# A two-layer graph network on one core: split 125-row transfers, a start without the node table, weights issued by GpSimd

## The chip, the cores and the metric

The kernel runs on one core of one Trainium2 chip. The core has TensorE (PE in the profile), VectorE (DVE), ScalarE (ACT), GpSimd (POOL), SyncE (SP, which only waits and issues transfers) and 16 DMA engines. The metric is device time in microseconds of one execution; lower is better. Before the change three executions took 832.0, 832.99 and 834.91 us, so the median is 832.99 us.

## The reference

A graph has 625 nodes (256 features each) and 20625 edges, sorted by destination. Two message-passing layers follow each other; all of it is float32.

```
# layer 0
e    = relu(edge_attr_256 @ We1 + be1) @ We2 + be2
msg  = relu(x[src] + e)
agg  = segment_sum(msg, dst)
x1   = layernorm(x + relu(((1+eps)*x + agg) @ Wn1 + bn1) @ Wn2 + bn2)
# layer 1
ei   = concat(x1[src], edge_attr_64)
msg  = sigmoid(ei @ Wg + bg) * (relu(ei @ W1 + b1) @ W2 + b2)
out  = layernorm(x1 + layernorm(x1 + segment_sum(msg, dst)) * gamma + beta)
```

## The kernel before, in words

Edges are worked in 41 blocks of 512 (four tiles of 128; the last block has two). Each engine runs its own program in a fixed written order, and semaphores join them. The order of the work is written by hand: `run_steps` calls a `step` function for each block, blocks 5 and on in a hardware loop of pairs where the engine uses one.

Layer 0, for block b. float32 products are made from parts: a value v is split into a rounded part ("hi") and a remainder ("lo"), and three matmuls hi*hi, lo*hi, hi*lo replace one.

- SP loads the edge features into `raw` (L259). ACT rounds them into `xh` (L421, `hi`), GpSimd subtracts and gives `xl` (L366, `lo`). These are two buffers, so block b+2 uses the buffer of block b.
- PE multiplies by We1 (`h_mm`, L582: four chunks of six matmuls). ACT evacuates each chunk twice (L450 `hh`, L453 `hf`, with bias and relu), DVE subtracts (`hl`, L934). `hf` has two buffers, so ACT's third chunk waits until DVE has done the first.
- PE multiplies by We2 (`z_mm`, L598: 48 matmuls).
- GpSimd fetches the four tiles of `x[src] + be2` by four indirect transfers out of `xtab`, a table in DRAM (`gather`, L357). DVE adds it to the product (`m0`, L943), ACT applies relu (L459), DVE splits the message in three bf16 parts (`rest0` L951, `low0` L957).
- PE multiplies these by a one-hot matrix of a window of 32 nodes (`scatter`, L566), and DVE adds the window to `acc` (L920).
- GpSimd also makes the remainder of the small edge features (`attr_lo`, L373), which SP stores for layer 1.

PE's order in step b is `h_mm(b)`, `z_mm(b-1)`, `scatter(b-2)`. GpSimd's is `gather(b)`, `lo(b+2)`, `attr_lo(b)`. DVE's is the second half of block b-2's split, `hl` of block b, `m0`, `rest0`, `low0` of block b-1. These names with a block in brackets are used below; `low0(0, 1)` is the second half of block 0.

At the start there is more. The table `xtab` must be made: SP loads `xn` (all of x, 125 rows) and `be2b` (be2 in every row), DVE adds them in five instructions (L872), SP writes the sum to `xtab` (L304). GpSimd waits for that write before its first gather (L394). DVE also computes whether every block fits into one window (L852 to L868), PE sums this over the partitions (L725), DVE makes a flag (L875), and every engine reads the flag and branches to the common or to the general case (`outside`). PE reads it (L728) after the first block's `h_mm`, which is written apart from the loop (L711 to L726); keep-warm matmuls (L708) come ahead of it. All weights of later use (W2, W1, Wg, Wn1, Wn2, xT, the biases) are issued by SP at L309 to L324, ahead of the loop.

Nodes are tiled 5 x 125. Behind layer 0, the products of x1 with W1 and Wg are written to the table `ptab` in DRAM, one transfer of 125 rows for each of five tiles (L335), and layer 1's gathers read from it (GpSimd waits for all five). At the end five transfers of 125 rows write `out` (L340), in the order `OUT_ORDER`, as DVE and ACT finish the tiles.

Of the kernel before, what the change touches and what calls it, by code (L numbers as in the profile page):

```python
# [32 lines left out]
P = 128  # L33
# [4 lines left out]
HEAD = HEAD_TILES * NP  # L38
HEAD_BLOCK = 33
# [20 lines left out]
WARM_START, WARM_DRAIN, WARM_EDGE = 15, 12, 40  # L60
# [38 lines left out]
def gnn_two_layers(nc, x, xT, src, dst, dst_first, efT, eaT, We1, be1, We2, be2, Wn1, bn1, Wn2, bn2, eps,  # L99
                   W1, b1, W2, b2, Wg, bg, gamma, beta, out):  # L100
    with ExitStack() as ctx:
# [105 lines left out]
        s_xtab, s_ptab, s_out = sem("s_xtab"), sem("s_ptab"), sem("s_out")  # L207
        pool_const, dve_const = sem("pool_const"), sem("dve_const")
        hi_w, lo_w = sem("hi_w"), sem("lo_w")
        xb2_ready, prep, base_ps, off_ps, flag_ready = sem("xb2_ready"), sem("prep"), sem("base_ps"), sem("off_ps"), sem("flag_ready")  # L210
# [43 lines left out]
        def _(sp):  # L254
# [55 lines left out]
            for h in range(2):  # L310
                for g, w in enumerate((W1, Wg)):
                    sp.dma_start(wp_raw[h * DE:(h + 1) * DE, g * D:(g + 1) * D], w[D:D + DE, :]).then_inc(s_wp, 16)
            for n in range(2):
                sp.dma_start(b2b[:, n, :], b2.partition_broadcast(P)).then_inc(s_b2, 16)
            for g, w in enumerate((W1, Wg)):
                sp.dma_start(wx[:, :, g * D:(g + 1) * D], rows(w[0:D, :], D)).then_inc(s_nodew, 16)
            sp.dma_start(wn1[:, :, :], rows(Wn1, HID)).then_inc(s_nodew, 16)
            sp.dma_start(wn2[:, :, :], rows(Wn2, D)).then_inc(s_nodew, 16)
            sp.dma_start(hT[:, :, :], rows(xT, NODES)).then_inc(s_nodew, 16)
            sp.dma_start(bn2b[:, :], bn2.partition_broadcast(NP)).then_inc(s_nodew, 16)  # L320
            sp.dma_start(bpb[:, 0:D], b1.partition_broadcast(NP)).then_inc(s_nodew, 16)
            sp.dma_start(bpb[:, D:2 * D], bg.partition_broadcast(NP)).then_inc(s_nodew, 16)
            sp.dma_start(gamma_b[:, :], gamma.partition_broadcast(P)).then_inc(s_nodew, 16)
            sp.dma_start(beta_b[:, :], beta.partition_broadcast(P)).then_inc(s_nodew, 16)  # L324
# [16 lines left out]
            sp.wait_ge(s_out, 16 * NT)  # L341


        @block.gpsimd
        def _(pool):
            pool.dma_start(first_i[:, :], dst_first).then_inc(s_idx, 16)
            pool.dma_start(dst_i[:, :], dst).then_inc(s_idx, 16)
# [27 lines left out]

            def step0(b, half, q):
# [5 lines left out]
            pool.wait_ge(L[0]["lo_done"], 1)  # L382
            lo(1, 1)
# [8 lines left out]

            pool.wait_ge(s_src, 16)
            pool.wait_ge(s_xtab, 16)  # L394
# [10 lines left out]
            pool.wait_ge(s_ptab, 16 * NT)  # L405
            gather(1, 0, ptab, 2 * D)
            for b in range(1, NBLK):
                gather(1, b, ptab, 2 * D)


        @block.scalar
        def _(act):
# [17 lines left out]

            hi(0, 0, 0)
# [3 lines left out]
            act.dma_start(be1c[:, :], be1).then_inc(s_small, 16)  # L435
            act.dma_start(bn1c[:, :], bn1).then_inc(s_small, 16)
            act.dma_start(epsp1[:, :], eps.partition_broadcast(P)).then_inc(s_small, 16)
# [59 lines left out]
            nc.scalar.activation(table_in[:, :], ln_eps[0:1, :], ACT.Sigmoid)  # L497

# [48 lines left out]
        def _(pe):  # L547
# [161 lines left out]

            pe.wait_ge(prep, 1)  # L710
            keep_warm(WARM_START)  # L711

            pe.wait_ge(hi_w, 1)
            pe.wait_ge(lo_w, 1)
            h_mm(0, 0, chunks=(0,))

            pe.wait_ge(prep, 2)
            nc.tensor.matmul(bank[6][:, 0:NBLK], ones1[0:1, :], first_f[0:1, :], start=True, stop=True).then_inc(base_ps, 1)
            h_mm(0, 0, chunks=(1,))
            pe.wait_ge(hi_w, 2)  # L720
            pe.wait_ge(lo_w, 2)
            h_mm(0, 0, chunks=(2,))

            pe.wait_ge(prep, 11)
# [108 lines left out]
        def _(dve):  # L833
# [37 lines left out]
            for t in range(NT):  # L871
                nc.vector.tensor_tensor(xb2[:, t, :], xn[:, t, :], be2b[0:NP, :], ALU.add).then_inc(xb2_ready, 1)  # L872
# [227 lines left out]
            for m in range(KH):  # L1100
                hl_chunk(0, 0, m)
# [171 lines left out]
```

## Time and profile before

| | |
|---|---|
| median of three executions | 832.99 us |
| the profiled execution's own time | 833.9 us |
| its span in the trace | 832.1 us |
| PE busy | 790.1 us (95%) |
| DVE busy | 638.2 us (77%) |
| POOL busy | 503.7 us (61%) |
| ACT busy | 461.0 us (55%) |
| moved by DMA | 120.16 MB |

The span is what the trace covers; the execution's own time is 1.8 us longer. A busy share tells only which engine has most to do. Where time can be won or lost is told by PE's idle stretches and by what ended each of them, and by the chain of waits, which follows the work back from the last instruction.

### The profile page before, as it was taken

How to read it: one execution, taken by the hardware profiler on the slowest of the kernel's cores; microseconds unless marked ns; L12 is line 12 of the kernel's file. 1: busy time of each engine (PE TensorE's matmuls, PEld its weight loads, DVE VectorE, ACT ScalarE, POOL GpSimd, SP SyncE). 2: the span in 40 equal slices, each digit the busy share in tenths (PEclk: the TensorE clock that was granted, in tenths of full speed). 3: DMA queues.
4: the chain of work that ended last, by engine and by line, in shares of the span. 5: the costliest groups of instructions: out<-in, count | busy, mean ns of one | idle time of the engine just before them, and what ended most of it. 6: DMA issues, size and time to landing. Idle time of an engine off the chain costs nothing.

```text
span 832.1 us, 19750 instructions
## 1 busy us (share of the span) xinstructions
PE 790.1 (95%) x6908; PEld 721.9 (87%) x6908; DVE 638.2 (77%) x965; ACT 461.0 (55%) x721; POOL 503.7 (61%) x417
## 2 busy tenths in 40 slices
PE   6899999999999999999999999879999999999991
PEld 5789899989998999899988898669999999899990
DVE  5398776777677767776776666349999999999995
ACT  4377665666566566656665553225555555555541
POOL 3577766676667666766674641266777766677710
PEclk9999999999999999999999999999999999999996
DMA  4884433443444344334433222176776676666621
GB/s 155 259 233 144 129 108 111 139 120 102 124 139 117 104 126 139 113 99 135 139 117 94 62 82 75 48 205 201 212 215 201 205 211 203 192 205 214 209 59 33
DMA packets 63705, 120.16 MB, mean 144 GB/s; under 512 B 9979, under 2 KB 31589, under 8 KB 63670
## 3 DMA queue, kind: packets, MB, share of 16 engines
q0 software_dynamic: 20864, 63.89, 27.1%
q1 hardware_dynamic: 42374, 55.82, 21.3%
q8 instruction: 20, 0.33, 0.2%
q14 instruction: 15, 0.12, 0.0%
q10 hardware_dynamic: 432, 0.00, 0.0%
HBM read 106.50 MB, written 13.18 MB: 144 GB/s over the span
## 4 chain that ended last, share of the span: by engine, by line
PE 85%; DMA 5%; DVE 4%; issue 3%; POOL 1%; SPq 0%; ACT 0%; DVEq 0%; ACTq 0%; POOLq 0%
PE bank L598 26%; PE bank L582 13%; PE u_banks L582 12%; PE bank L790 12%; PE bank L566 6%; PE bank L758 4%; PE u_banks L777 3%; PE bank L760 2%; PE bank L762 2%; PE u_banks L778 2%; DMA xg<-ptab,src_all 2%; POOL xg L357 1%; DMA be2b<-in_be 1%; DMA xtab<-yn 1%; DMA xg<-xtab,src_all 1%
## 5 line engine op out<-in xcount | busy, mean ns | idle before, releaser
L357 POOL DMA_INDIRECT xg<-ptab,src_all x162 | 178.7, 1103 | 81.4 <-issue 41.6
L357 POOL DMA_INDIRECT xg<-xtab,src_all x162 | 177.3, 1094 | 55.5 <-issue 39.0
L598 PE MATMUL bank<-we_h,hh 128*128 128x256 f32 x648 | 182.5, 282 | 0.3 <-DVE mf_gate L943 0.3
L598 PE MATMUL bank<-we_h,hl 128*128 128x256 f32 x648 | 181.1, 280 | 0.0
L598 PE MATMUL bank<-we_l,hh 128*128 128x256 f32 x648 | 180.7, 279 | 0.0
L366 POOL TENSOR_TENSOR xl<-raw,xh 128x1024 fp32r<-128x1024 f32 (+1 forms) x40 | 94.6, 2364 | 120.7 <-ACT xh L421 120.7
L934 DVE TENSOR_TENSOR hl<-hf,hh 128x512 fp32r<-128x512 f32 (+1 forms) x164 | 115.4, 708 | 57.6 <-ACT hf L453 57.3
L459 ACT ACTIVATE mf_gate<-mf_gate 128x512 f32<-128x512 f32 x81 | 51.2, 632 | 138.8 <-DVE mf_gate L943 138.5
L598 PEld LDWEIGHTS bank<-we_h,hh 128*128 128x128 f32 x648 | 121.3, 187 | 2.8 <-issue 1.4
L598 PEld LDWEIGHTS bank<-we_l,hh 128*128 128x128 f32 x648 | 121.8, 188 | 2.0 <-issue 0.7
L598 PEld LDWEIGHTS bank<-we_h,hl 128*128 128x128 f32 x648 | 121.6, 188 | 0.0
L957 DVE TENSOR_TENSOR low<-rf 128x512 bf16<-128x512 f32 x81 | 106.7, 1317 | 0.1
L943 DVE TENSOR_TENSOR mf_gate<-bank,xg 128x512 f32<-128x512 f32 x81 | 56.0, 691 | 55.3 <-PE bank L598 53.3
L511 ACT ACTIVATE hh<-bank 128x512 fp32r<-128x512 f32 (+1 forms) x82 | 48.7, 594 | 79.5 <-PE bank L762 79.5
L951 DVE TENSOR_TENSOR rf<-mf_gate 128x512 f32<-128x512 f32 x81 | 69.3, 856 | 28.6 <-ACT mf_gate L459 28.6
L790 PE MATMUL bank<-w_h,hh 128*128 128x256 f32 x324 | 90.1, 278 | 0.5 <-ACT bank L520 0.5
L790 PE MATMUL bank<-w_h,hl 128*128 128x256 f32 x324 | 90.0, 278 | 0.0
L790 PE MATMUL bank<-w_l,hh 128*128 128x256 f32 x324 | 90.0, 278 | 0.0
L582 PE MATMUL bank<-xh,we_h 128*128 128x512 f32 (+1 forms) x164 | 67.9, 414 | 8.6 <-issue 3.5
L450 ACT ACTIVATE hh<-bank,be1c 128x512 fp32r<-128x512 f32 (+1 forms) x82 | 56.0, 682 | 36.0 <-PE bank L582 33.5
L520 ACT ACTIVATE bank<-b2b 128x512 f32<-128x512 f32 x81 | 48.7, 602 | 39.4 <-DVE mf_gate L1158 35.2
L582 PE MATMUL bank<-xl,we_h 128*128 128x512 f32 (+1 forms) x164 | 64.3, 392 | 0.0
(146 smaller groups left out, 2052.9 us busy)
## 6 DMA issues: line engine op xcount, KB each, us to landing
raw<-in_efT SPq DMA_DIRECT2D x40, 512.0 KB, 3.9
eparts<-ex SPq DMA_DIRECT2D x80, 128.0 KB
xh<-eparts SPq DMA_DIRECT2D x40, 256.0 KB
er<-in_eaT SPq DMA_DIRECT2D x80, 64.0 KB
xg<-xtab,src_all POOLq DMA_INDIRECT x162
xg<-ptab,src_all POOLq DMA_INDIRECT x162
wn<-in_Wn SPq DMA_DIRECT2D x2, 512.0 KB
ptab<-mf_gate SPq DMA_DIRECT2D x4, 250.0 KB
```

The lines of the kernel that those rows point to most:

```text
L357: nc.gpsimd.indirect_dma_start(xg[:, q, t, 0:width], None, table, bass.IndirectOffsetOnAxis(ap=src_all[:, b * TPB + t:b * TPB + t + 1].bit ...
L366: nc.gpsimd.tensor_tensor(xl[:, q, :, 0:e], raw[:, q, :, 0:e], xh[:, q, :, 0:e].bitcast(F32), ALU.subtract).then_inc(L[0]["lo_done"], 1)
L450: nc.scalar.activation(hh[:, q, m, 0:e], bank[m][:, 0:e], ACT.Relu, bias=be1c[:, m:m + 1])
L459: nc.scalar.activation(mf[:, q, tiles, :], mf[:, q, tiles, :], ACT.Relu).then_inc(L[0]["relu_done"], 1)
L566: mm = nc.tensor.matmul(sums_at(k, u)[:, f * WIN:(f + 1) * WIN], part, onehot[:, u, t, :], start=(t == 0 and n == 0), stop=(t == tiles_of( ...
L582: mm = nc.tensor.matmul(bank[m][:, 0:e], we1[w][:, k, m * P:(m + 1) * P], v[:, q, k, 0:e], start=(n == 0), stop=(n == len(passes) - 1))
L598: mm = nc.tensor.matmul(bank[4 + c][:, (t % 2) * D:(t % 2 + 1) * D], v[:, q, k, t * P:(t + 1) * P], we2[w][:, k, :], start=(n == 0), stop= ...
L790: mm = nc.tensor.matmul(bank[4 + c][:, (t % 2) * D:(t % 2 + 1) * D], lhs, rhs, start=False, stop=(n == len(passes) - 1), skip_group_check= ...
L934: nc.vector.tensor_tensor(hl[:, q, m, 0:e], hf[:, m % 2, 0:e], hh[:, q, m, 0:e].bitcast(F32), ALU.subtract).then_inc(L[0]["hl_done"], 1)
L943: nc.vector.tensor_tensor(mf[:, q, 2 * c:2 * c + 2, :], bank[4 + c][:, :].rearrange("p (t d) -> p t d", t=2), xg[:, q, 2 * c:2 * c + 2, 0: ...
L951: nc.vector.tensor_tensor(rf[:, q, tiles, :], m, upper(m), ALU.subtract).then_inc(L[0]["rest_done"], 1)
L957: nc.vector.tensor_tensor(low[:, q, tiles, :], rf[:, q, tiles, :], upper(rf[:, q, tiles, :]), ALU.subtract).then_inc(L[0]["mp2_done"], 1)
```

## The change

1. Transfers of 125 rows between SBUF and DRAM are cut in two, rows 0 to 111 and rows 112 to 124 (`ROW_PARTS`): `xn`, `xtab`, the `ptab` writes and the `out` writes. The small part of the last `ptab` tile is issued by ACT, the small parts of `out` by GpSimd.
2. Blocks 0 and 1 gather straight from x in DRAM, and GpSimd then adds be2 in SBUF (`bias_rows`, one instruction of 128x1024 elements for each block); `m0` of these two blocks waits for it (`biased`). From block 2 on gathers use `xtab` as before. DVE's five adds that make the table move behind `hl(0)`.
3. The later weights are issued by GpSimd, in its steps 4 to 10 (`weights`), no longer by SP ahead of the loop. ACT issues `first_i`, `dst_i` and its three small loads ahead of its first activation. GpSimd's constants (iota, ident, zero) come ahead of `lo(1)`.
4. The first block's `h_mm` runs by passes: all four chunks hi*hi first, then lo*hi and hi*lo chunk by chunk (`first_pass`). There is one keep-warm matmul less.

```diff
+ROW_PARTS = (slice(0, NP // 16 * 16), slice(NP // 16 * 16, NP))
-WARM_START, WARM_DRAIN, WARM_EDGE = 15, 12, 40
+WARM_START, WARM_DRAIN, WARM_EDGE = 14, 12, 40
+DIRECT = 2
...
-            sp.dma_start(xn[:, :, :], x.rearrange("(t p) d -> p t d", p=NP)).then_inc(s_x, 16)
-            sp.dma_start(be2b[:, :], be2.partition_broadcast(P)).then_inc(s_x, 16)
-
-            sp.wait_ge(xb2_ready, NT)
-            sp.dma_start(xtab.rearrange("(t p) d -> p t d", p=NP), xb2[:, :, :]).then_inc(s_xtab, 16)
             load0(2, 1, 0)
+            sp.dma_start(be2b[:, :], be2.partition_broadcast(P)).then_inc(s_be2, 16)
             load0(3, 1, 1)
+            for part in ROW_PARTS:
+                sp.dma_start(xn[part, :, :], x.rearrange("(t p) d -> p t d", p=NP)[part, :, :]).then_inc(s_x, 16)
             load_attr(0, 0, 0)
             load_attr(1, 0, 1)
-            sp.dma_start(w2_raw[:, :, :], rows(W2, D)).then_inc(s_w2, 16)
...
+            sp.wait_ge(xb2_ready, NT)
+            for part in ROW_PARTS:
+                sp.dma_start(xtab.rearrange("(t p) d -> p t d", p=NP)[part, :, :], xb2[part, :, :]).then_inc(s_xtab, 16)
...
-                sp.dma_start(ptab[t * NP:(t + 1) * NP, :], pt_head[:, t, :] if t < HEAD_TILES else pt_last).then_inc(s_ptab, 16)
+                p_rows = ptab[t * NP:(t + 1) * NP, :]
+                for part in ROW_PARTS[0:2 if t < HEAD_TILES else 1]:
+                    sp.dma_start(p_rows[part, :], pt_head[part, t, :] if t < HEAD_TILES else pt_last[part, :]).then_inc(s_ptab, 16)
...
-                sp.dma_start(out[t * NP:(t + 1) * NP, :], yn[:, t, :]).then_inc(s_out, 16)
+                sp.dma_start(out[t * NP:(t + 1) * NP, :][ROW_PARTS[0], :], yn[ROW_PARTS[0], t, :]).then_inc(s_out, 16)
...
+            def bias_rows(b, q):
+
+                pool.wait_ge(gathered[0][q], all_gathered(b, b // 2))
+                rows_in = xg[:, q, :, 0:D]
+                nc.gpsimd.tensor_tensor(rows_in, rows_in, be2b[:, :].rearrange("p (o d) -> p o d", o=1).broadcast_to([P, TPB, D]),
+                                        ALU.add).then_inc(biased, 1)
+
             def step0(b, half, q):
-                gather(0, b, xtab, D)
-                if not isinstance(b, int) or b + 2 < NBLK:
+                if b == DIRECT:
+                    pool.wait_ge(s_xtab, 32)
+                gather(0, b, x if b < DIRECT else xtab, D)
+                if b + 2 < NBLK:
                     lo(b + 2, q)
+                if b == 0:
+                    pool.wait_ge(s_be2, 16)
+                if b < DIRECT:
+                    bias_rows(b, q)
                 attr_lo(b, q)
+                weights(b)
...
             pool.wait_ge(s_src, 16)
-            pool.wait_ge(s_xtab, 16)
...
+            for g, t in OUT_ORDER:
+                pool.wait_ge(res_done[g], t - FIN_GROUPS[g][0] + 1)
+                pool.dma_start(out[t * NP:(t + 1) * NP, :][ROW_PARTS[1], :], yn[ROW_PARTS[1], t, :]).then_inc(s_out_rest, 16)
...
+            act.wait_ge(p_done, NT)
+            act.dma_start(ptab[HEAD:NODES, :][ROW_PARTS[1], :], pt_last[ROW_PARTS[1], :]).then_inc(s_ptab, 16)
...
+            def first_pass(m, x_part, w_part):
+
+                v = (xh, xl)[x_part]
+                for k in range(KD):
+                    mm = nc.tensor.matmul(bank[m][:, 0:BLK], we1[w_part][:, k, m * P:(m + 1) * P], v[:, 0, k, :],
+                                          start=(x_part + w_part + k == 0), stop=(x_part == 1 and k == KD - 1), skip_group_check=True)
+                return mm
...
+            pe.wait_ge(L[0]["hi_done"], 1)
+            for m in range(KH):
+                pe.wait_ge(hi_w, m // 2 + 1)
+                first_pass(m, 0, 0)
...
-            dve.wait_ge(s_x, 32)
-            for t in range(NT):
-                nc.vector.tensor_tensor(xb2[:, t, :], xn[:, t, :], be2b[0:NP, :], ALU.add).then_inc(xb2_ready, 1)
...
             for m in range(KH):
                 hl_chunk(0, 0, m)
+            dve.wait_ge(s_be2, 16)
+            dve.wait_ge(s_x, 32)
+            for t in range(NT):
+                nc.vector.tensor_tensor(xb2[:, t, :], xn[:, t, :], be2b[0:NP, :], ALU.add).then_inc(xb2_ready, 1)
```

GpSimd's order at the start of the program, before (`xl` is made by `lo`, `xg` filled by a gather, `ex` made by `attr_lo`):

```order
L346 DMA first_i<-in_dst_first 1x41
L347 DMA dst_i<-in_dst 128x162
L348 DMA src_all<-in_src 128x162
...
L366 TENSOR_TENSOR xl<-raw,xh 128x1024
L385 IOTA iota 128x640
...
L391 MEMSET acc 128x1312
L357 DMA xg<-xtab,src_all 128x256 x4
L366 TENSOR_TENSOR xl<-raw,xh 128x1024
L373 TENSOR_TENSOR ex<-er,ex 128x256
```

The same stretch of GpSimd's program after the change, up to the gather of block 1:

```order
L337 DMA src_all<-in_src 128x162
...
L411 IOTA iota 128x640
...
L417 MEMSET acc 128x1312
L355 TENSOR_TENSOR xl<-raw,xh 128x1024
L346 DMA xg<-in_x,src_all 128x256 x4
L355 TENSOR_TENSOR xl<-raw,xh 128x1024
L395 TENSOR_TENSOR xg<-xg,be2b 128x4x256
L362 TENSOR_TENSOR ex<-er,ex 128x256
L346 DMA xg<-in_x,src_all 128x256 x4
```

The constants moved ahead of the first `xl`, the gather reads x in place of the table, and an add of 128x4x256 stands between `xl` of block 2 and `ex` of block 0; block 1 has one too.

DVE's order from the end of the window check to the second block's `hl`, before (`yn` holds the sum for the table, `off_i` is the flag, `hl` the remainder of a chunk):

```order
L868 TENSOR_TENSOR off<-off,low_count 1x1
L872 TENSOR_TENSOR yn<-xn,be2b 125x256 x5
L875 TENSOR_SCALAR off_i<-bank 1x1
L877 TENSOR_TENSOR we_l<-w_raws,we_h 128x1024
L934 TENSOR_TENSOR hl<-hf,hh 128x512 x4
L1103 TENSOR_SCALAR epsp<-epsp 128x1
```

And DVE's order there after the change:

```order
L910 TENSOR_TENSOR off<-off,low_count 1x1
L913 TENSOR_SCALAR off_i<-bank 1x1
L915 TENSOR_TENSOR we_l<-w_raws,we_h 128x1024
L972 TENSOR_TENSOR hl<-hf,hh 128x512 x4
L1145 TENSOR_TENSOR yn<-xn,be2b 125x256 x5
L1147 TENSOR_SCALAR epsp<-epsp 128x1
```

The five adds stand no longer ahead of the flag and of `hl(0)`, but behind them and ahead of `hl(1)`.

PE's order in the first block after the change (before, each chunk had its six matmuls together, with L718 behind the first and L725 behind the third):

```order
L748 MATMUL bank<-xh,we_h 128x512 x4
L748 MATMUL u_banks<-xh,we_h 128x512 x4
L748 MATMUL bank<-xh,we_l 128x512 x2
L748 MATMUL bank<-xl,we_h 128x512 x2
L761 MATMUL bank<-first_f,ones 128x41
...
L768 MATMUL bank<-off,ones_f 128x1
L748 MATMUL u_banks<-xh,we_l 128x512 x2
L748 MATMUL u_banks<-xl,we_h 128x512 x2
```

Eight matmuls that need neither `xl` nor `we_l` now come first; only four stand behind the product for the flag.

## Rows read from the trace of the kernel before

**Rows 1.** Chain of waits, 0 to 86 us: start, length, what.

```profile
4.42 11.66 DMA be2b<-in_be
...
17.96 8.85 DMA xtab<-yn
...
31.49 8.55 DMA xg<-xtab,src_all
...
47.90 0.77 PE bank L566 x24
48.67 2.84 PE bank L582 x12
...
54.23 5.65 PE bank L598 x48
...
84.09 1.91 PE bank L582 x8
```

**Rows 2.** Timeline of PE: start, length, instruction, idle before and its end.

```profile
13.96 0.38 PE L725 MATMUL bank<-off,ones_f 128*128 128x1 f32 x2 [1.01 <-DVE off L868]
19.18 0.49 PE L582 MATMUL bank<-xh,we_h 128*128 128x512 f32 x1 [3.36 <-issue]
34.91 0.47 PE L582 MATMUL bank<-xh,we_h 128*128 128x512 f32 x1 [2.79 <-POOL xl L366]
```

**Rows 3.** Timeline of DVE at the start.

```profile
10.77 2.41 DVE L865 TENSOR_TENSOR clamp<-clamp,dst_r 128x162 f32<-128x162 f32 x1
...
17.85 0.14 DVE L875 TENSOR_SCALAR off_i<-bank 1x1 int32<-1x1 f32 x1
17.92 1.20 DVE L877 TENSOR_TENSOR we_l<-w_raws,we_h 128x1024 fp32r<-128x1024 f32 x1
...
32.14 3.27 DVE L934 TENSOR_TENSOR hl<-hf,hh 128x512 fp32r<-128x512 f32 x1 [9.75 <-ACT hf L453]
```

**Rows 4.** Timeline of GpSimd (POOL), start and step 4.

```profile
1.97 0.64 POOL L347 DMA_DIRECT2D dst_i<-in_dst  x1
...
10.58 2.41 POOL L366 TENSOR_TENSOR xl<-raw,xh 128x1024 fp32r<-128x1024 f32 x1 [7.43 <-ACT xh L421]
...
34.76 1.24 POOL L373 TENSOR_TENSOR ex<-er,ex 128x256 fp32r<-128x256 f32 x1
...
72.41 2.40 POOL L366 TENSOR_TENSOR xl<-raw,xh 128x1024 fp32r<-128x1024 f32 x1 [1.22 <-ACT xh L421]
```

**Rows 5.** Timeline of ACT and of its queue (ACTq) at the start.

```profile
0.75 1.28 ACT L421 ACT_TABLE_LOAD   x1 [0.75 <-PEq L1266]
4.92 1.06 ACT L421 ACTIVATE xh<-raw 128x1024 fp32r<-128x1024 f32 x1 [2.88 <-DMA raw<-in_efT]
...
7.68 0.45 ACTq L436 DMA_DIRECT2D bn1c<-in_bn  x1
```

**Rows 6.** Busy time by engine; last columns PE clock, DMA share, GB/s.

```profile
20.00:21.00 1.00, 1.00 (x4) 0.81 (x3) 0.85 (x2) 1.00 (x3) 0.00 (x0) 0.50 0.33 112
...
536.00:537.00 1.00, 1.00 (x11) 1.00 (x10) 0.00 (x0) 0.00 (x0) 0.00 (x0) 1.00 0.32 117
...
826.00:827.00 1.00, 0.00 (x0) 0.00 (x0) 0.00 (x0) 0.00 (x0) 0.00 (x0) 0.50 0.33 105
```

**Rows 7.** Chain of waits at layer 1's start.

```profile
534.81 3.95 DMA ptab<-xg
```

**Rows 8.** Timelines of GpSimd and PE at layer 1's start.

```profile
540.29 0.95 POOL L357 DMA_INDIRECT xg<-ptab,src_all  x1 [0.30 <-issue]
...
546.47 0.66 PE L758 MATMUL bank<-ident,xg 128*128 128x128 f32 x4 [2.07 <-DMA xg<-ptab,src_all]
```

**Rows 9.** SP's timeline at the end.

```profile
823.36 2.28 SPq L340 DMA_DIRECT2D out<-yn  x5
```

**Rows 10.** Waits of SP's queue: total us, times, longest.

```profile
SPq L101 <- DMA out<-yn: 6.1, 1, 6.1
```

**Rows 11.** DMA issues: KB, us from issue to landing.

```profile
first_i<-in_dst_first POOLq DMA_DIRECT2D x1, 0.2 KB, 3.8
```

More of the change, by code:

```diff
@@ L374, in attr_lo, with weights @@
                                         ALU.subtract).then_inc(e_lo, 1)
+            def weights(b):
+                if b == 4:
+                    pool.dma_start(w2_raw[:, :, :], rows(W2, D)).then_inc(s_w2, 16)
+                    for h in range(2):
+                        for g, w in enumerate((W1, Wg)):
+                            pool.dma_start(wp_raw[h * DE:(h + 1) * DE, g * D:(g + 1) * D], w[D:D + DE, :]).then_inc(s_wp, 16)
+                elif b == 5:
+                    for n in range(2):
+                        pool.dma_start(b2b[:, n, :], b2.partition_broadcast(P)).then_inc(s_b2, 16)
+                    pool.dma_start(hT[:, :, :], rows(xT, NODES)).then_inc(s_nodew, 16)
+                elif b == 6:
+                    for g, w in enumerate((W1, Wg)):
+                        pool.dma_start(wx[:, :, g * D:(g + 1) * D], rows(w[0:D, :], D)).then_inc(s_nodew, 16)
+                elif b == 7:
+                    pool.dma_start(wn1[:, :, :], rows(Wn1, HID)).then_inc(s_nodew, 16)
+                elif b == 8:
+                    pool.dma_start(wn2[:, :, :], rows(Wn2, D)).then_inc(s_nodew, 16)
+                elif b == 9:
+                    pool.dma_start(bn2b[:, :], bn2.partition_broadcast(NP)).then_inc(s_nodew, 16)
+                    pool.dma_start(bpb[:, 0:D], b1.partition_broadcast(NP)).then_inc(s_nodew, 16)
+                    pool.dma_start(bpb[:, D:2 * D], bg.partition_broadcast(NP)).then_inc(s_nodew, 16)
+                elif b == 10:
+                    pool.dma_start(gamma_b[:, :], gamma.partition_broadcast(P)).then_inc(s_nodew, 16)
+                    pool.dma_start(beta_b[:, :], beta.partition_broadcast(P)).then_inc(s_nodew, 16)
@@ L429, in attr_hi @@
                 nc.scalar.activation(ex[:, q, 0, 0:w], er[:, q, 0:w], ACT.Copy).then_inc(e_hi, 1)
+            act.dma_start(first_i[:, :], dst_first).then_inc(s_idx, 16)
+            act.dma_start(dst_i[:, :], dst).then_inc(s_idx, 16)
+            act.dma_start(be1c[:, :], be1).then_inc(s_small, 16)
+            act.dma_start(bn1c[:, :], bn1).then_inc(s_small, 16)
+            act.dma_start(epsp1[:, :], eps.partition_broadcast(P)).then_inc(s_small, 16)
             hi(0, 0, 0)
@@ L708, in keep_warm @@
                     nc.tensor.matmul(spare[:, 0:P], ones_f[:, :], ones_f[:, :], start=True, stop=True)
+            def first_pass(m, x_part, w_part):
[4 more added lines that the diff above has]
+                return mm
             pe.wait_ge(prep, 1)
             keep_warm(WARM_START)
[L713 to L724, printed above, removed]
-            nc.tensor.matmul(bank[7][:, 0:1], ones_f[:, :], off[:, :], start=True, stop=True).then_inc(off_ps, 1)
-            h_mm(0, 0, chunks=(3,))
+            pe.wait_ge(L[0]["hi_done"], 1)
+            for m in range(KH):
+                pe.wait_ge(hi_w, m // 2 + 1)
+                first_pass(m, 0, 0)
+            for m in range(KH):
+                if m == 1:
+                    pe.wait_ge(prep, 2)
+                    nc.tensor.matmul(bank[6][:, 0:NBLK], ones1[0:1, :], first_f[0:1, :], start=True, stop=True).then_inc(base_ps, 1)
+                pe.wait_ge(lo_w, m // 2 + 1)
+                first_pass(m, 0, 1)
+                pe.wait_ge(L[0]["lo_done"], 1)
+                first_pass(m, 1, 0).then_inc(L[0]["h_mm"], 1)
+                if m == KH - 2:
+                    pe.wait_ge(prep, 11)
+                    nc.tensor.matmul(bank[7][:, 0:1], ones_f[:, :], off[:, :], start=True, stop=True).then_inc(off_ps, 1)
             pe.wait_ge(flag_ready, 1)
@@ L940, in m0 @@
                     dve.wait_ge(gathered[0][q], all_gathered(b, half))
+                    if isinstance(b, int) and b < DIRECT:
+                        dve.wait_ge(biased, b + 1)
                     if at_least(b, 2):
```

30 lines of the change are left out of this document (6 added, 24 removed).

## The prediction, made before the changed kernel ran

> **What bounds the kernel now.** I read the chain of waits first, then the idle stretches of PE, then the timelines of DVE, GpSimd and SP where PE idles, then the windows for clock and DMA share. From 48.67 on, in layer 0, the chain is nothing but PE work, 5.56 us of h_mm (48.67 to 54.23), 5.65 of z_mm and one scatter, 11.8 us for each block ((84.09 - 48.67) / 3) [rows 1]; an edit there that touches no PE instruction is worth nothing as long as its cover holds. What can be won lies in three places. The first is the start, up to h_mm(3) at 48.67: the chain goes through the landing of be2b (16.08), the write of xtab (8.85 us, to 26.81) and the first gathers (to 40.04) [rows 1]. PE idles 3.36 us for the branch and 2.79 us for xl(2) [rows 2], and then waits for block 0's message. The second is layer 1's start, where the last ptab write takes 3.95 us [rows 7] and PE idles 2.07 us for the first gathers [rows 8]. The third is the end: SP still waits 6.1 us for the out writes [rows 10] after its five issues end at 825.64 [rows 9].
>
> **The start.** PE's work from the first h_mm to h_mm(3) is 3 x 5.56 + 2 x 5.65 + 0.77 = 28.8 us [rows 1]. I follow the new order with the old durations.
>
> h_mm(0): its first eight matmuls need only hi parts, so PE starts about 1.3 us sooner, but it still stops for the sum behind L725, which was ready at 13.96 [rows 2]. DVE's compare (2.41 us, from 10.77) ended only when GpSimd's xl (10.58, 2.41 us) did [rows 3, 4]. GpSimd's constants ahead of lo(1) do not move lo(1), since it waits for ACT [rows 4]. So 13.96 stays, and I cost the pass order itself at nothing but this: one chunk less stands behind. The remaining chunk of h_mm(0) loses two of its six matmuls and ends at 15.3.
>
> Flag and branch: before, the flag came at 17.99, because the five table adds, which waited for be2b, stood ahead of it [rows 3]; PE went on at 19.18 [rows 2], 1.2 us later. Now the flag is there at 14.5, PE branches at 15.7, and h_mm(1) starts 3.5 us sooner. Its pace also improves: the granted clock was 0.50 in 20 to 21 [rows 6], after the idle stretch, the 1.2 GHz level. With 0.4 us of idle in its place I expect 1.00, and h_mm(1) takes 5.56. PE could then run h_mm(1) to 21.3, z_mm(0) to 26.9, h_mm(2) to 32.5, z_mm(1) to 38.1. xl(2) no longer waits for the gathers that waited for xtab: GpSimd does lo(1) to 13.0, the four gathers from x to 18.0 (4 x 1.25 [rows 8]), and lo(2) from about 19.4, when ACT has rounded it, to 21.8. So the 2.79 us of idle go.
>
> What is late next is scatter(0), for which DVE must have split block 0's message. A DVE operation with two SBUF inputs stands still while GpSimd runs one: hl took 3.27 us at 32.14 beside xl in place of some 0.7 [rows 3]. hl(0) now ends at 19.0 (14.5, we_l 1.20 [rows 3], then four hl interleaved with ACT). The five table adds follow, and run into lo(2) (19.4 to 21.8), bias_rows(0) (2.4, like xl, the same 1024 elements: to 24.2) and attr_lo(0) (1.24 [rows 4], to 25.4). DVE gets about one operation in at each seam, so the adds end at 25.9, DVE's own branch at 27.2 (1.2 as PE's), hl(1) and the one-hot at 30.7. That is where m0(0) starts. Before, m0(0) started when the gather landed, 40.04, and scatter(0) at 47.90 [rows 1]: 7.86 us later, with one xl and one ex of GpSimd in it. Now bias_rows(1) stands between them, 2.4 us more, of which DVE gets back 0.6 in the additional seam. scatter(0): 30.7 + 7.86 + 1.8 = 40.4; h_mm(3): 41.2, against 48.67. **The start gives 7.5 us.**
>
> Bounds. If DVE's chain is never late, PE alone decides: 38.1 + 0.77 = 38.9, a gain of 9.8. If the gathers from x land as late as before (8.55 us after the last issue [rows 1], not the 3.8 of a small GpSimd transfer [rows 11]), bias_rows(0) starts at 25.3 and not at 21.8, all behind it is 3.5 us later, and the gain is 4.0. I take 7.5, since the big loads that filled the queues then are gone from that stretch.
>
> Other moves at the start: ACT issues five small transfers ahead of its table load: 5 x 0.45 + 1.28 = 3.5 us from 0.75 on, to 4.3, and the first raw lands at 4.92 [rows 5]. Cover 0.6 us; without it PE starts later by the excess, but L725 is waited for anyway. SP: be2b, x and attr loads now stand behind load0(2) and load0(3), which wait for lo(0) and lo(1) (13.0); x is needed at 19.0. xtab is issued at 26, ahead of load0(4), and gather(2) starts near 39, so the table has some 10 us to land, more than the 8.85 it took [rows 1].
>
> **The weights on GpSimd.** 17 direct transfers in steps 4 to 10: 5, 3, 2, 1, 1, 3, 2. One took 0.64 us of GpSimd [rows 4]. Its step is 4 x 1.25 + 2.40 + 1.2 = 8.6 us [rows 4, 8], PE's is 11.8 [rows 1], so it has 3.2 to spare; step 4 gets 3.2. Hidden. From above: if each run of 128 rows cost as much as a gather's 1.25 us, the steps would get 4, 4, 4, 2, 4, 3, 2 such units, and GpSimd would fall behind by at most 7 us, at step 9. xl(6) is ready at 74.8 and PE takes it at 84.09 [rows 1, 4], 9.3 us of cover. So zero, at both ends. The DMA queues carry the same bytes, later.
>
> **The ptab writes.** While 125-row transfers are alone the DMA share stands at 0.32 and 0.33 [rows 6], 5 of 16 engines, at 105 to 117 GB/s. A tile of 250 KB then drains in 2.3 us; the last one's 3.95 [rows 7] I read as its own 2.3, a remainder of 0.6 of the tile ahead and 1.0 that is fixed. Over 16 engines, at three times the rate, it drains in 0.7 and finds nothing ahead of it: 1.7, so it lands near 536.5 in place of 538.76. The 13 rows that ACT issues cost 0.45 [rows 5] and 26 KB, no later. PE idled 2.07 [rows 8], so at most that is won here; I take **1.8**, with 0.8 (13 rows landing 3 us after issue) and 2.1 as ends.
>
> **The out writes.** The big parts: five issues to 825.64 [rows 9], each drained before the next is issued; even with 3.8 us from the last issue's start, 825.2, they are in by 829. The small parts go through GpSimd, five issues of 0.64 [rows 4] from 823.35, the last started at 825.9, and 3.8 us to landing [rows 11]: 829.7. Before, 825.64 + 6.1 = 831.7 [rows 9, 10]. **2.0**, with 0.5 (each issue 0.95 like a gather) and 3.5 (13 rows landing in 2.3 us) as ends. What is late next is the small part, not the big one.
>
> At this place the Trainium skill speaks against the change: DMA: Bandwidth & Descriptors, Rules for kernel authors, says that two transfers to disjoint partition halves serialize and one transfer is as good. By that rule these two terms would be zero and the sum 7.5. The same page, Why a DMA increments its semaphore by 16, says that the engines used are the largest number up to 16 that divides the rows, so 5 for 125 and 16 for 112; the share of 0.32 agrees with this second rule [rows 6], and the first is meant for transfers that already use all engines.
>
> **Sum.** 7.5 + 1.8 + 2.0 = 11.3 us. Against the profiled execution's own 833.9 that is 822.6; against the median, 832.99, 0.9 lower, 821.7. I predict 822.
>
> **The rivals.**
> - PE alone decides at the start (9.8), and the ends give 2.1 and 3: 14.9 us, 818. For it: DVE's lateness is computed from seams of 0.6 us. Against: before, the same two engines held each other for 3.27 us [rows 3].
> - The start gives only 4.0, because the gathers from x land late or GpSimd's adds hold DVE longer: 4.0 + 3.8 = 7.8, 825. Or the split does nothing while the start gives 7.5, which is the same time.
> - Slower: GpSimd's direct transfers cost far more than 0.64 each. GpSimd's spare time over seven steps is 7 x 3.2 = 22.4 and its cover 9.3; PE waits from 31.7 / 17 = 1.9 us for each transfer on, and the gain of 11.3 is eaten at 2.5. At 2.8 the time is 838. Against it: 0.64 [rows 4].
> - The change doesn't do what it says: m0(0) waits for a bias that is later than the table was. Then bias_rows(0) would have to end after 40; it is 16 us away.
>
> **How the numbers follow.** The forecast (start 6 to 9, 819 to 825) 0.6; PE alone 0.12; start or split short 0.22; slower 0.04; remainder about no change 0.02. The range 816.5 to 828 holds the first three and leaves out what lies beyond their ends. A change within 0.3% (2.5 us) cannot be told from none here. Faster 0.94, same 0.02, slower 0.04.
>
> **What would show it.** Right: h_mm(1) starts near 15.7 at clock 1.00; no idle of PE ahead of h_mm(2); some 2 us of idle ahead of scatter(0), ended by DVE's low; h_mm(3) near 41; PE without idle in blocks 4 to 10; DMA share near 1 and short in the out writes; the last wait of SP for the small parts. Wrong: bias_rows(0) waiting for a gather beyond 22, direct transfers of over 2 us on GpSimd, PE waiting for xl in steps 6 to 12, or a half clock in h_mm(1).

## The result, and the profile after

The changed kernel took 824.78 us (median of six executions, 821.83 to 827.67), the kernel before, on the same chip, 832.65 (831.72 to 834.91). The ratio is 0.9905, with a 95% interval of 0.9882 to 0.9929: 7.9 us faster. Measured once more with the experiments, the unaltered changed kernel stood at 822.96 us, ratio 0.9872 [0.9847, 0.9897], 9.8 us faster. The forecast was 822. The profiled execution took 821.83 us, its span is 820.0 us, PE is busy 787.8 us (96%). Against the profiled execution of before (833.9) that is 12.1 us less, where the sum said 11.3; but it was the fastest of its six, and that of before lay above its median, so this pair flatters the change.

The chain of waits of the changed kernel at the start; start, length, what:

```profile
2.65 7.70 DMA raw<-in_efT
...
16.38 5.87 DMA er<-in_eaT
...
31.76 0.73 DVE low L997
38.25 0.68 DVE rf L991
...
39.45 0.75 DVE low L997
40.24 0.77 PE bank L600 x24
41.01 2.82 PE bank L616 x12
...
52.20 0.61 PE bank L600 x24
52.81 2.82 PE bank L616 x12
```

The landing of be2b, the write of xtab and the first gathers are gone from it [rows 1]. New in it is the landing of `er`, the small edge features: ACT waited 2.86 us for it. What DVE then lost to it is small, 0.30 us of waiting for ACT's `hf` at 23.88. h_mm(3) starts at 41.01 in place of 48.67, and the blocks follow each other in 11.8 us as before. The timeline of PE has these idle stretches up to there (start, length, instruction, idle before it and its end). It sets the start of a matmul up to 0.2 us before the chain does:

```profile
14.21 0.38 PE L768 MATMUL bank<-off,ones_f 128*128 128x1 f32 x2 [1.65 <-DVE off L910]
16.02 0.77 PE L616 MATMUL bank<-xh,we_h 128*128 128x512 f32 x1 [0.39 <-issue]
...
40.24 0.19 PE L600 MATMUL bank<-onehot,mf_gate 128*128 128x32 bf16 x1 [0.22 <-DVE low L997]
```

The 3.36 us for the branch and the 2.79 us for xl(2) are gone [rows 2]. VectorE's timeline shows what set the first scatter:

```profile
12.05 1.92 DVE L909 TENSOR_TENSOR off<-off,clamp 17x1 f32<-17x1 f32 x1
...
21.16 2.35 DVE L1145 TENSOR_TENSOR yn<-xn,be2b 125x256 f32<-125x256 f32 x5 [1.97 <-DMA xn<-in_x]
...
29.08 0.68 DVE L983 TENSOR_TENSOR mf_gate<-bank,xg 128x512 f32<-128x512 f32 x1
...
31.68 6.65 DVE L997 TENSOR_TENSOR low<-rf 128x512 bf16<-128x512 f32 x1
```

And GpSimd's timeline shows what held `low` for 6.65 us: three operations with nothing between them, from 32.30 to 37.77. The first gather now starts at 14.13.

```profile
14.13 1.03 POOL L346 DMA_INDIRECT xg<-in_x,src_all  x1 [0.17 <-issue]
...
23.40 2.41 POOL L395 TENSOR_TENSOR xg<-xg,be2b 128x1024 f32<-128x1024 f32 x1 [1.50 <-DMA xg<-in_x,src_all]
...
32.30 2.42 POOL L355 TENSOR_TENSOR xl<-raw,xh 128x1024 fp32r<-128x1024 f32 x1
34.66 2.42 POOL L395 TENSOR_TENSOR xg<-xg,be2b 128x1024 f32<-128x1024 f32 x1
37.02 0.75 POOL L362 TENSOR_TENSOR ex<-er,ex 128x256 fp32r<-128x256 f32 x1
```

At layer 1's start the chain has the last table write, which took 3.95 us before [rows 7]:

```profile
525.59 2.32 DMA ptab<-xg
```

The windows, whose last three columns are PE's clock, the DMA share and GB/s, show the second block's h_mm (16 to 20) and the output writes (813 on):

```profile
16.00:18.00 2.00, 1.98 (x5) 1.61 (x6) 1.84 (x3) 1.38 (x3) 1.70 (x2) 0.50 0.98 350
18.00:20.00 2.00, 2.00 (x8) 1.57 (x7) 0.72 (x2) 1.41 (x2) 1.53 (x3) 0.68 1.15 307
...
814.00:815.00 1.00, 0.00 (x0) 0.00 (x0) 0.00 (x0) 0.00 (x0) 1.00 (x3) 0.50 0.90 269
815.00:816.00 1.00, 0.00 (x0) 0.00 (x0) 0.00 (x0) 0.00 (x0) 0.23 (x1) 0.50 0.72 229
816.00:817.00 1.00, 0.00 (x0) 0.00 (x0) 0.00 (x0) 0.00 (x0) 0.00 (x0) 0.50 0.01 4
```

The output moves with a share of 0.90 and 269 GB/s, not 0.33 and 105 [rows 6], and by 816 it is done. The waits of SP's queue tell what came after that (us in total, times, longest); before there was one wait of 6.1 us for the writes [rows 10], and 0.2 at the program's end:

```profile
SPq L103 <- PEq L103: 2.6, 1, 2.6
SPq L332 <- DMA out<-yn: 2.5, 1, 2.5
```

The first output issue stands at 812.37 (823.36 before [rows 9]), and the span ends 7.63 us behind it (8.74 before). So the two profiled executions differ by 10.99 us up to the first output issue and by 1.11 behind it.

### The profile page after: what moved, and what is told of

It is laid out like the page before. It is cut to its first block, busy times and chain, and to the rows that moved or that the text cites. A ratio compares the mean times of both kernels' runs of the same rounds, so it can differ in the third digit from the quotient of the medians.

```text
span 820.0 us, 19758 instructions
## 1 busy us (share of the span) xinstructions
PE 787.8 (96%) x6906; PEld 720.2 (88%) x6906; DVE 641.0 (78%) x965; ACT 460.8 (56%) x721; POOL 517.2 (63%) x439
## 4 chain that ended last, share of the span: by engine, by line
PE 85%; DVE 4%; DMA 4%; issue 3%; POOL 2%; ACT 1%; SPq 0%; DVEq 0%; POOLq 0%
PE bank L632 26%; PE bank L616 13%; PE u_banks L616 12%; PE bank L832 11%; PE bank L600 6%; PE bank L800 4%; PE u_banks L819 2%; PE bank L802 2%; PE bank L804 2%; PE u_banks L820 2%; DMA xg<-ptab,src_all 2%; POOL xg L346 2%; DMA raw<-in_efT 1%; PE bank L655 1%; PE bank L644 1%
## 5 line engine op out<-in xcount | busy, mean ns | idle before, releaser
L346 POOL DMA_INDIRECT xg<-xtab,src_all x154 | 167.3, 1087 | 42.1 <-issue 38.6
L997 DVE TENSOR_TENSOR low<-rf 128x512 bf16<-128x512 f32 x81 | 111.7, 1379 | 0.1
L832 PEld LDWEIGHTS bank<-w_h,hh 128*128 128x128 f32 x324 | 60.8, 188 | 2.2 <-issue 0.5
```

The costliest lines, as they stand in the source:

```text
L346: nc.gpsimd.indirect_dma_start(xg[:, q, t, 0:width], None, table, bass.IndirectOffsetOnAxis(ap=src_all[:, b * TPB + t:b * TPB + t + 1].bit ...
L832: mm = nc.tensor.matmul(bank[4 + c][:, (t % 2) * D:(t % 2 + 1) * D], lhs, rhs, start=False, stop=(n == len(passes) - 1), skip_group_check= ...
L997: nc.vector.tensor_tensor(low[:, q, tiles, :], rf[:, q, tiles, :], upper(rf[:, q, tiles, :]), ALU.subtract).then_inc(L[0]["mp2_done"], 1)
```

## The experiments

Twelve kernels ran in three comparisons, each with the kernel before on the same chip (medians 832.72, 831.07 and 833.30 us). Medians of different comparisons are set side by side by their ratios. The first comparison has the unaltered kernel, the split alone, ScalarE's issues in the changed kernel and the kernel without gathers from x. The second has the weights by SP again, the split with ScalarE's issues, the keep-warm matmuls and the kernel without the adds of be2. The third has the other four. Each kernel has one trace.

**The changed kernel, unaltered.** 

> The changed kernel again, unaltered, as the reference of this call and to see which of its runs the first profile was. Its first six runs spread from 821.8 to 827.7 us, and the profiled one was the fastest. Theory A (the gain of the profiled run, 12.1 us, is the change's; the rest is scatter of layer 1): the median is again near 824.8, h_mm(3) starts at 41.0 and the first layer-1 matmul on gathered rows near 535.4 in every trace, and slower runs are longer behind that. Theory B (the start itself varies): h_mm(3) starts at another time in this trace, by up to 5 us.

822.96 us, ratio 0.9872 [0.9847, 0.9897]. In its profiled execution, the slowest of the six, the clock was 1.00 from 16 to 20, and PE then idled 2.28 us ahead of the first scatter, which came at 40.86. The clock fell after that idle stretch instead, in h_mm(3), which the first profile had at full clock:

```profile
40.86 0.21 PE L600 MATMUL bank<-onehot,mf_gate 128*128 128x32 bf16 x1 [2.28 <-DVE low L997]
```

So h_mm(5) starts at 66.42, where the first profile had 64.45 and the kernel before 72.13. Theory A did not hold: 2.0 us of the difference between the two profiles arise at the start, and 1.7 more at the end of layer 0, where the clock fell too. The start itself varies by 2 us, and the comparisons of h_mm(5) below are to be read with that.

**The split alone.** On the kernel before:

```diff
-sp.dma_start(xn[:, :, :], ...)
+for part in ROW_PARTS:
+    sp.dma_start(xn[part, :, :], ...)
```

and the same for xtab, ptab and out, all issued by SP.

> The kernel before with nothing but the split of its 125-row transfers in 112 and 13 rows, all issued by SP. Forecast of the theory that these transfers used 5 of 16 engines and that the start waits for two of them: be2b lands sooner than 16.08 and xtab in some 4 to 5 us in place of 8.85, together 3 to 6 us at the start; the last ptab write 2.3 in place of 3.95 (1.6); the end 2 to 3 us shorter: 7 to 10 us in all. The rival, that two parts serialize: 0 to 1 us.

823.53 us, ratio 0.9889 [0.9866, 0.9911], where the unaltered kernel had 0.9872 in the same comparison: 9.2 us of gain against 9.8, which these intervals do not tell apart. The forecast of 7 to 10 us held, and that of its parts too: 4.9 us at the start, ptab written in 1.90 us, the end 2.7 us shorter. Its chain at the start holds the write of xtab, 3.41 us long, against 8.85 [rows 1]:

```profile
16.14 3.41 DMA xtab<-yn
```

Its SP issued be2b at 5.41 in 0.36 us; before, that issue, behind the undivided `xn`, took 5.55 us. PE's idle stretches show what it won and what it lost:

```profile
39.64 0.19 PE L572 MATMUL bank<-onehot,mf_gate 128*128 128x32 bf16 x1 [0.17 <-DVE low L963]
...
53.17 0.19 PE L572 MATMUL bank<-onehot,mf_gate 128*128 128x32 bf16 x1 [1.57 <-DVE low L963]
```

The first scatter is even 0.6 us earlier than in the changed kernel, without one gather from x. But the second waits 1.57 us, the clock falls in the h_mm behind it, and h_mm(5) starts at 67.25, where the changed kernel has 64.45 and 66.42 and the kernel before 72.13. Up to there the split alone wins 4.9 us, the whole change 7.7 and 5.7.

**The small output parts by ScalarE.**

```diff
-pool.dma_start(out[...][ROW_PARTS[1], :], ...)
+act.dma_start(out[...][ROW_PARTS[1], :], ...)
```

> The changed kernel with the five small out parts issued by ACT in place of GpSimd. In its trace all data had landed by 817.1 (2.5 us behind SP's last issue), but SP then waited 2.6 us more at the program's end. Theory: the end waits for GpSimd to finish its own transfers; without them that wait is 0.2 us as before, and the end is 2.4 us sooner. Rival: the wait is for the small parts' landing whoever issues them: then no change.

820.35 us, ratio 0.9848 [0.9824, 0.9872], 2.6 us below the unaltered kernel in the same comparison, though the intervals overlap. The waits of its SP at the end:

```profile
SPq L330 <- ACT yn L573: 32.1, 1, 32.1
SPq L332 <- DMA out<-yn: 1.4, 1, 1.4
SPq L103 <- DMA out<-yn: 0.5, 1, 0.5
SPq L103 <- PEq L103: 0.2, 1, 0.2
```

From the first output issue to the end of the span it takes 4.6 us, not 7.6. The 2.6 us behind the landings are gone with GpSimd's transfers; 0.2 are left.

**No gathers from x.** `DIRECT = 2` becomes `DIRECT = 0`.

> The changed kernel with DIRECT = 0: blocks 0 and 1 gather from xtab, no add on GpSimd, everything else as changed. Theory (the start's gain comes from not waiting for the table): xtab is issued at 23.5 and lands near 27, gather(0) starts there in place of 14.1; m0(0) starts near 36 in place of 29.1 and scatter(0) near 44 to 46: 4 to 6 us slower than the changed kernel. Rival (DVE's hold by GpSimd's adds costs as much as the early gather wins): within 1.5 us of it.

830.73 us, ratio 0.9971 [0.9950, 0.9991]: nearly all of the gain is gone, 7.8 us, more than the 4 to 6 expected. The first scatter came at 48.50, not at 44 to 46. Its GpSimd waits for the table:

```profile
27.55 1.03 POOL L346 DMA_INDIRECT xg<-xtab,src_all  x1 [13.65 <-DMA xtab<-yn]
```

and its PE for xl(2), which stands behind these gathers and which the expectation had left out:

```profile
34.81 0.77 PE L616 MATMUL bank<-xh,we_h 128*128 128x512 f32 x1 [5.93 <-issue]
```

In the kernel with the split alone the first gather started at 20.38. Here the table is later because the change loads x behind the edge features of blocks 2 and 3. So in this kernel the start's gain hangs on the gathers from x; but they repair what the later load of x costs, and the split alone, with a table made early, has its first scatter just as soon.

**The weights by SP again.** The changed kernel, with the 17 transfers ahead of SP's loop.

> The changed kernel, but the 17 later weight transfers are issued by SP ahead of its loop again, not by GpSimd. Theory (where the weights are issued costs nothing on either engine, since all of it lies beside TensorE): the loop's pace stays at 11.8 to 12.0 us for each block, and the time is within 1 us of the unaltered changed kernel (822.96 in the last comparison). Rival (the transfers of the weights in the queues at 25 to 45 us make the gathers or the load of block 4 late, which is what moving them to GpSimd avoids): TensorE idles ahead of the matmuls of block 2 to 4 by 1 us or more, and the time is 2 to 5 us longer.

824.14 us, ratio 0.9922 [0.9894, 0.9951]. SP's timeline, first and last weight and the load of block 4:

```profile
24.77 1.11 SPq L314 DMA_DIRECT2D w_raw<-in_W  x1
...
38.21 0.49 SPq L329 DMA_DIRECT2D beta_b<-in_beta  x1
38.75 0.58 SPq L262 DMA_DIRECT2D raw<-in_efT  x1
```

In the changed kernel this load was issued at 24.43. Here it is issued 14.3 us later, and what waits for it, in ACT's timeline, gets it only at 48.8:

```profile
48.84 1.06 ACT L467 ACTIVATE xh<-raw 128x1024 fp32r<-128x1024 f32 x1 [4.59 <-DMA raw<-in_efT]
```

ACT's relu of block 1's second half stands behind this activation, DVE's `low` behind the relu, and PE waits for it:

```profile
54.72 0.19 PE L616 MATMUL bank<-onehot,mf_gate 128*128 128x32 bf16 x1 [2.76 <-DVE low L1013]
```

h_mm(5) starts at 67.16, 2.7 us later than in the first profile of the changed kernel, but only 0.7 later than in the second. The rival's idle stretch is there, though it ends ahead of block 1's scatter and not at an h_mm, and neither profile of the changed kernel has it. It is the idle stretch of the split alone, which also has the weights on SP. The time does not decide: 0.9922 is within the interval of the changed kernel's first ratio (0.9905) and 4.2 us above its second (0.9872).

**The weights by GpSimd alone**, on the kernel before.

> The kernel before, with the weights issued by GpSimd in steps 4 to 10 and nothing else changed. Theory (moving them pays only once the start is earlier, since before, the load of block 4 was issued with 8 us to spare): the h_mm of block 3 starts at 48.5 as before, no idle stretch goes, ratio 0.997 to 1.003. Rival (the queues are relieved, and xtab or the gathers of blocks 0 and 1 land sooner): h_mm of block 3 earlier by 1 us or more, ratio below 0.997. Rival E (GpSimd pays for the issues): ratio above 1.003.

832.19 us, ratio 0.9991 [0.9970, 1.0011]; h_mm(5) at 72.57 (72.13 before). Moving the weights without the split gives nothing, and GpSimd's 17 issues cost nothing that this measurement can tell (between 2.5 us won and 0.9 lost).

**The split, with the small output parts by ScalarE**, the weights on SP.

> The kernel before with the 125-row transfers split, all issued by SP, but the small parts of the output by ScalarE. Nothing else of the change. Theory (the split is the whole of the gain at the start and at layer 1, and the end is set by who issues the small parts): start as with the split alone (first scatter 39.6), end as with ScalarE issuing (4.6 us from the first output issue to the end, in place of 6.0): 1.4 us less than the split alone (823.53), 822.1, and within 1.5 us of the changed kernel with ScalarE issuing (820.35). Rival (gathers straight from x, or the weights on GpSimd, give something of their own): it stays 2 us or more above the changed kernel with ScalarE issuing.

821.58 us, ratio 0.9872 [0.9844, 0.9900]. From the first output issue to the end 5.3 us; block 1's scatter again late, at 54.15 behind 2.42 us of idle, and h_mm(5) at 68.07. By the ratios it stands 2 us above the changed kernel with ScalarE issuing, just at the rival's bound, and the intervals overlap; the late scatter is clear in the trace, and the next run says which part is missing.

**The same with the weights on GpSimd.**

> The kernel before with the 125-row transfers split, small output parts by ScalarE, and the weights issued by GpSimd in steps 4 to 10. Gathers all from the table, first block by chunks. In the two kernels where SP issues the weights ahead of its loop beside split transfers, TensorE idles 1.57 to 2.76 us ahead of the scatter of block 1, behind a load of block 4 that SP issues only near 39, and its sixth h_mm starts at 67.2 to 68.1 in place of 64.45. Theory C (the weights in SP's queue are what costs this, and neither the gathers from x nor the pass order adds anything): the idle stretch goes, the h_mm of block 5 starts at 63.9 to 64.6, 2.5 us or more earlier than with the weights on SP, and the time is within 1 us of the changed kernel with ScalarE issuing the small output parts (820.35 in its comparison, ratio 0.9848), ratio 0.983 to 0.988. Rival D (the direct gathers are needed as well: the table's transfer or the four gathers of block 0 fill the queues): it stays at 66 or later, ratio 0.988 or more.

819.75 us, ratio 0.9840 [0.9816, 0.9864], the lowest of all. It lies clear of the changed kernel's first ratio (0.9905) and overlaps its second (0.9872). SP now issues the load of block 4 at 27.33, and the first scatter is PE's last idle stretch there:

```profile
39.32 0.19 PE L585 MATMUL bank<-onehot,mf_gate 128*128 128x32 bf16 x1 [0.18 <-DVE low L976]
```

Block 1's scatter starts at 51.16 without idle, h_mm(5) at 63.57, 4.5 us earlier than with the weights on SP. About 2.5 of these are the idle stretch, 1.5 the half clock that followed it, and 0.4 the earlier first scatter. Theory C held: gathers from x, be2 on GpSimd and the pass order are not needed.

**Keep-warm matmuls in the idle stretch for the flag.**

```diff
+keep_warm(7)
 pe.wait_ge(prep, 11)
```

> The changed kernel with seven keep-warm matmuls put where TensorE idled 1.65 us ahead of the product for the flag. Theory A (the idle stretch ahead of L768 is what lets the clock fall in the second block's first matmuls): the granted clock there is 1.00, the second block's matmuls last 5.6 us and not 7.1; then VectorE's message of block 0 is late instead, TensorE idles some 2 us before the first scatter as forecast, and the scatter starts at 39.8 to 40.4 as before: time within 0.7 us of the unaltered kernel. Theory B (TensorE's own work sets the first scatter's start): it starts 1.5 us earlier, at 38.8, and the time falls by 1 to 1.5 us.

823.36 us, ratio 0.9905 [0.9878, 0.9932]. The window:

```profile
16.00:18.00 2.00, 2.00 (x9) 1.65 (x10) 1.81 (x3) 1.45 (x3) 1.70 (x2) 1.00 0.99 343
```

and PE ahead of the first scatter:

```profile
40.21 0.19 PE L600 MATMUL bank<-onehot,mf_gate 128*128 128x32 bf16 x1 [1.76 <-DVE low L998]
```

Theory A's second half held: with a full clock DVE is late, and the scatter comes when it came with the half clock. Its first half is not shown: with the same 1.55 us of idle there, the unaltered kernel in its second profile had a clock of 1.00, and the kernel with the weights on SP one of 0.56 from 16 to 18.

**The same, without the adds of be2.** The messages of blocks 0 and 1 lack be2.

> The changed kernel with the seven keep-warm matmuls, and without GpSimd's two adds of be2 and the wait for them: be2 is not added to the messages of blocks 0 and 1. Theory A (VectorE is held by GpSimd's three operations in a row, and sets the first scatter as long as the clock is full): two operations of 2.4 us are gone from the stretch, the operation held 6.65 us becomes 4.2 or less, and the first scatter starts between 37.5 and 38.9, TensorE's own limit: 1.5 to 2.5 us less than with the adds. Theory B (TensorE or the gathers set it): no more than 0.3 us less.

820.50 us, ratio 0.9857 [0.9830, 0.9884], 2.9 us below the run with the adds in the same comparison; the traces account for 1.8 of these. DVE's first `low`, held 6.65 us in the changed kernel:

```profile
30.80 2.75 DVE L992 TENSOR_TENSOR low<-rf 128x512 bf16<-128x512 f32 x1
```

The first scatter starts at 38.38, with no idle ahead of it, 1.8 us earlier than with the adds; that is PE's own limit (the prediction had PE free for it at 38.1). DVE's second `low` starts at 35.22, not 39.45, so DVE won 4.2 us, of which PE could take only these. Theory A held: with a full clock the two adds cost 1.8 us there.

**The first block by chunks.** `h_mm(0)` as before, in the changed kernel.

> The changed kernel, but the first block's h_mm by chunks as before, with 14 keep-warm matmuls. Theory: the sum behind L725 of before (ready at 14 to 14.2) decides when TensorE goes on, the pass order only fills TensorE before that; behind it stand six matmuls and not four, 0.5 us: scatter of block 0 within 0.5 us of 40.24, h_mm of block 5 at 64.4 to 65.4, time within 0.7 us of the unaltered changed kernel. Rival (the passes give more, as TensorE waits for xl and we_l ahead of the chunks): TensorE reaches L768 later than 14.2, and everything behind it is later by 1 us or more.

823.63 us, ratio 0.9885 [0.9856, 0.9915]; the changed kernel had 0.9905 and 0.9872, so the time held. The expected scatter did not: it came at 41.76, behind 4.04 us of idle, the clock then fell as in the unaltered kernel's second profile, and h_mm(5) started at 67.30. PE was not late (the flag's product at 13.30, 0.9 earlier); GpSimd's xl(1) came at 12.47 in place of 11.59, and the first add of be2, which waited for the gathers, at 26.17 in place of 23.40. Whether this belongs to the order or to this execution one trace doesn't tell.

**Keep-warm matmuls and ScalarE's issues together.**

> The changed kernel with the small output parts issued by ScalarE and seven keep-warm matmuls ahead of the product for the flag. Theory: the two gains are apart; ScalarE issuing gives 2 to 2.6 us as it did alone, the keep-warm matmuls keep the clock at 1.00 in the second block's h_mm but give nothing, since VectorE's low sets the first scatter at 40.2: time as with ScalarE issuing alone, ratio 0.983 to 0.987. Rival (the full clock is passed on, and half-clock stretches later on go as well): ratio below 0.983.

820.89 us, ratio 0.9855 [0.9832, 0.9879], no better than ScalarE's issues alone (0.9848), as the theory said.

## Why the prediction was right, and where not

**The total** was right: 822, against 824.8 and 823.0. The sum of 11.3 was nearer to the 12.1 between the two profiled executions than to the medians, which give 7.9 and 9.8, and part of that nearness is luck. Where the time went, by stages of the three traces:

| stage | forecast | first profile | second profile |
|---|---|---|---|
| start, up to h_mm(5) | 7.5 | 7.7 | 5.7 |
| from there to the last table write | 0 | 1.5 | -0.1 |
| last table write | 1.8 | 1.6 | 1.6 |
| layer 1 behind it, to the first output issue | 0 | 0.1 | 1.1 |
| output | 2.0 | 1.1 | 0.7 |
| sum | 11.3 | 12.1 | 9.1 |

The second row is in no step of the sum. At the end of layer 0 the clock fell in some executions and not in others: from the last h_mm to the last table write it took 31.43 us before, 29.75 in the first profile after, 31.42 in the second. The kernel before with only the weights moved took 1.4 us less there than the kernel before as well, so this is not the split's or the new start's. It gave the first profile 1.5 us, where the output gave 0.9 less than forecast.

**The start, 7.5: right in size in the first profile** (7.66; the first scatter at 40.24, forecast 40.4), by terms that missed and made up for each other. `m0(0)` began at 29.08, not 30.7; the add of be2 at 23.40, not 21.8, because the gathers landed later, yet it ended before m0 needed it. DVE got no seam: one `low` stood for 6.65 us through three operations of GpSimd, where I had let it through at each. h_mm(1) began at 16.02, near the forecast 15.7, but at the 1.2 GHz level, the granted clock being 0.50 from 16 to 18 us and 0.68 from 18 to 20; "I expect 1.00" failed in this execution and held in the other. It cost nothing, since it fell into the idle stretch ahead of the first scatter: with the full clock the scatter came at 40.21. That DVE sets this scatter was the forecast's main step, and it is shown from both sides: idle of 1.76 and 2.28 us when the clock was full, and 1.8 us won without the adds. What that idle stretch can cost was put at nothing: in the second profile the clock fell behind it, h_mm(3) took 6.8 us and not 5.5, and the start gave 5.7. The clock fell there after 4.04 us of idle too, but not after 1.76, and at block 1 not after 2.76 in the changed kernel with the weights on SP, while it did after 1.57 in the split alone; these traces give no rule for it.

**The start, what the forecast overlooked.** It put the 7.5 down to the gathers from x and the earlier flag, and for this kernel that stands: the table is gone from the chain, and with `DIRECT = 0` nearly all of the gain goes. But it gave the split nothing before layer 1. The split alone brings the first scatter to 39.64: be2b is issued in 0.36 us and not 5.55, and xtab is written in 3.41 us and not 8.85. I had read the low DMA share of such transfers from the trace of before; I applied it to the ptab and output writes, and not to the transfers that stood on the start's chain [rows 1].

**The weights, 0: right as a cost, wrong as a value.** GpSimd's issues took 0.55 to 0.81 us each, and no PE wait came of them. But "zero, at both ends" left out what SP gains. Its 17 issues last 13.9 us, and the load of block 4 stood behind them. With the old start that load was in time; with the new start it is late, and PE idles 1.57 to 2.76 us ahead of block 1's scatter in all three kernels that have the split and the weights on SP, and in no other. In the kernels without gathers from x h_mm(5) comes 4.5 us later by it (68.07 against 63.57). In the changed kernel it comes at 67.16, against 64.45 and 66.42, so what the move is worth there lies between 0.7 and 2.7 us and is not settled. "What is late next" was asked once, for block 0's scatter, and not again for block 1's. The four cases: h_mm(5) at 72.13 before, 72.57 with the weights moved, 67.25 and 68.07 with the split, 63.57 with both.

**The ptab term, 1.8: right.** 3.95 less 2.32 is 1.63. PE's idle stretch of 2.07 us ahead of the first gathered rows shrank to 0.28; the next one, for the second block's gathers, stayed (3.19 before, 3.50 after), and ended 1.5 us sooner behind the write's issue. The prediction's ceiling of 2.07 had counted the first of the two alone. ScalarE's issue of the last small part won nothing: the three kernels in which SP issues both parts wrote the tile in 1.90 to 1.93 us, those with ScalarE's issue in 2.30 to 2.32. By the rule of the Trainium skill that speaks against the change (DMA: Bandwidth & Descriptors, Rules for kernel authors) the ptab and output terms would have been zero. The measurement decides against it for rows of 125. It agrees with that page's other rule, on the number of engines (Why a DMA increments its semaphore by 16 and not by 1): the share in the output writes rose from 0.33 to 0.90.

**The output term, 2.0: too high,** 1.1 in the first profile and 0.7 in the second. The transfers were faster than I had reckoned: by 816 the data was out, 3.6 us after the first issue. The mis-sized step is "what is late next is the small part". Late was the program's end, 2.6 us behind SP's last wait for the writes (2.3 in the second profile), where the sum had kept the 0.2 of before; with ScalarE as the issuer 0.2 us were left of it, and the ratio fell with it. That GpSimd's own transfers are what it waits for there is inferred from this exchange; the trace names only a wait at the program's end.

**The rivals.** "It doesn't do what it says" was far off: the first add of be2 ended at 25.81, where it would have had to end after 40. GpSimd's direct transfers took at most a third of the 2.5 us each at which the gain would have been eaten.

## What to carry to other kernels

Look for transfers whose DMA share stays as low as that of the 125-row transfers here (0.32 to 0.33) while they move alone, wherever a chain of waits goes through them, and split them there first. When a start gets earlier by several microseconds, ask for each queue which transfer behind it had just those microseconds to spare: a move worth nothing by itself (0.9991) brought 2.7 us by the ratios (0.9872 to 0.9840, with intervals that overlap) and 4.5 us at h_mm(5) beside the split that makes the load late. An edit that starts work sooner by putting operations on GpSimd pays with VectorE's time. The lowest ratio is that of the plain kernel: the split, the weights out of SP's way, and the last small writes issued by ScalarE (0.9840). The changed kernel with ScalarE's issues (0.9848) is not told apart from it.

## What the hardware showed that I had not expected

An operation of VectorE with two SBUF operands can stand through several of GpSimd's in a row: 6.65 us through three, with no gap taken between them, and 2.75 us once the adds are gone. SP's issue of be2b took 5.55 us behind the undivided load of x, and 0.36 behind the divided one; that the few engines of the transfer ahead are the reason is inferred from this exchange. When GpSimd had issued the last direct transfers, the program ended 2.3 to 2.6 us after SP's last wait for them, in all seven traces; with SP or ScalarE as the issuer it was 0.2, in the other seven. An idle stretch of PE of nearly the same length was followed by the half clock in one execution and not in another.
